# Four attention stages of one kernel: 32-row mask products, an earlier bias sum, 128-column weight loads and scores issued in turn with the transposed scores

**Trace summary.** How to read it: one execution, slowest core, us unless ns; L and a number is a source line. 1 busy time by engine, 2 the same in 40 slices (tenths; PEclk the granted TensorE clock), 3 DMA queues, 4 the chain that set the end, 5 groups by cost and what they waited for, 6 DMA issues and landing times. The chain is left out here.

```text
span 2713.4 us, 85246 instructions
## 1 busy us (share of the span) xinstructions
PE 2295.9 (85%) x32277; PEld 1704.8 (63%) x32279; DVE 1772.2 (65%) x3804; ACT 1653.9 (61%) x2423; POOL 632.6 (23%) x682
## 2 busy tenths in 40 slices
PE   2999988999999999979999453699999776999976
PEld 1777765766666666757777322476666565777754
DVE  5676667677676767746666698354544486667778
ACT  1666667887778778846556358354444453667642
POOL 2333320000000000023333022323222055334315
PEclk9999998999999999979989775799999898999989
DMA  5111100000000000001111000111010000111101
GB/s 204 47 46 60 45 32 31 2 2 2 2 2 1 2 2 1 2 31 54 53 45 49 13 0 0 38 40 48 33 48 32 17 0 9 55 59 60 51 19 54
DMA packets 79004, 87.69 MB, mean 32 GB/s; under 512 B 9008, under 2 KB 74544, under 8 KB 77744
## 3 DMA queue, kind: packets, MB, share of 16 engines
q1 hardware_dynamic: 78768, 84.16, 8.8%
HBM read 14.92 MB, written 4.19 MB: 7 GB/s over the span
## 5 line engine op out<-in xcount | busy, mean ns | idle before, releaser
L667 DVE TENSOR_REDUCE att_top<-bank 128x8 bf16<-128x960 f32 x512 | 591.5, 1155 | 482.3 <-PE bank L400 267.1
L611 ACT ACTIVATE att_probs<-bank 120x1024 f32<-120x1024 f32 x384 | 393.4, 1025 | 378.8 <-PE bank L444 378.8
L1067 DVE SCALAR_TENSOR_TENSOR moe_h_part<-moe_hid,moe_h_part 128x1024 f16<-128x1024 f32 x256 | 311.4, 1224 | 216.8 <-ACT moe_h_part L983 216.3
L921 PEld LDWEIGHTS bank<-moe_w_part,moe_h_part 128*128 128x128 f16 x6144 | 356.6, 98 | 60.6 <-DVE moe_h_part L1067 29.6
L921 PE MATMUL bank<-moe_w_part,moe_h_part 128*128 128x128 f16 x6144 | 370.6, 219 | 26.2 <-DVE moe_h_part L1067 22.5
L910 PE MATMUL bank<-moe_x_part,moe_w_part 128*128 128x512 f16 x1536 | 363.2, 387 | 15.7 <-issue 14.5
L974 ACT ACTIVATE moe_hid<-bank 128x512 f32<-128x512 f32 x512 | 295.7, 595 | 128.1 <-PE bank L910 122.1
L444 PE MATMUL bank<-neg_ident,att_top 128*120 128x128 bf16 x4096 | 342.9, 228 | 4.2 <-issue 4.2
L444 PEld LDWEIGHTS bank<-neg_ident,att_top 128*120 128x120 bf16 x4096 | 286.8, 137 | 54.3 <-issue 6.0
L458 PE MATMUL bank<-att_probs,att_v_pad 120*32 120x128 f32 x8192 | 279.1, 277 | 1.0 <-ACT att_probs L611 1.0
L983 ACT ACTIVATE moe_h_part<-moe_hid 128x1024 f16<-128x1024 f32 x256 | 270.1, 1055 | 4.1
(11 more groups left out here) (215 smaller groups left out, 3404.3 us busy)
## 6 DMA issues: line engine op xcount, KB each, us to landing
att_q_stack<-att_q_part SPq DMA_DIRECT2D x256, 128.0 KB, 2.1
att_k_stack<-att_k_part SPq DMA_DIRECT2D x256, 120.0 KB, 2.1
x_res<-in_x SPq DMA_DIRECT2D x4, 1024.0 KB, 8.7
out<-x_res SPq DMA_DIRECT2D x16, 256.0 KB, 2.0
ctxT<-in_ctx SPq DMA_DIRECT2D x2, 1920.0 KB, 22.7
pack_sb<-in_pack SPq DMA_DIRECT2D x1, 2123.0 KB, 16.6
w_sb<-in_w SPq DMA_DIRECT2D x1, 2048.0 KB, 29.1
moe_w<-in_w SPq DMA_DIRECT2D x8, 256.0 KB, 4.3
```

What stands on the lines that cost most here:

```text
L611: last = a.activation(o, i, ACT.Exp, scale=LIFT ** -2)
L667: v.tensor_reduce(top[u % 2][:], S[:, :, 0:GK].rearrange("p g (j k) -> p g j k", j=PART), AX.X, ALU.max)\
L921: last = t.matmul(Y[e % 2][:, b * D:(b + 1) * D], h_part[e % 2][:, h, c, b * P:(b + 1) * P], w2_part[:, e, w, c, :], start=c == 0 and k == ...
L1067: return v.scalar_tensor_tensor(out=out, in0=full, scalar=lift, in1=hi, op0=ALU.mult, op1=ALU.subtract)
```

**Starting point.**

| | before |
|---|---|
| median of 3 runs (range) | 2711.43 us (2711.29 to 2721.96) |
| profiled execution, its span | 2715.21 us, 2713.4 us |
| TensorE busy with products | 2295.9 us, 85% |
| VectorE, ScalarE, GpSimd busy | 1772.2 us, 1653.9 us, 632.6 us |
| second attention, 1300 to 1400 us | 39 maxima, granted clock 0.92 |
| third attention, 1900 to 2000 us | 30 maxima, granted clock 0.97 |
| fourth attention, 2400 to 2500 us | 44 maxima, granted clock 1.00 |

**Reference program.**

```python
x = x + _L0_xattn_ref(_layernorm(x), ctx, lens, ...)      # masked by lengths, projected
x = x + _L0_ffn_ref(_layernorm(x), ...)
x = x + _L1_xattn_ref(_layernorm(x), ctx, ctx, ...)       # no mask, no projection
x = x + _L1_ffn_ref(_layernorm(x), ...)
x = x + _L2_xattn_ref(_layernorm(x), ctx, ctx, mask, ...) # mask, projected
x = x + _L2_ffn_ref(_layernorm(x), ...)
x = x + _L3_xattn_ref(_layernorm(x), ctx, ...)            # no mask, projected
x = x + _L3_ffn_ref(_layernorm(x), ...)

# _L2_xattn_ref; mask is (1, 1, 128, 120), shared by batches and heads
logits = jnp.einsum('bhqd,bhkd->bhqk', qh, kh) * inv_sqrt_dk
logits = logits + mask * -1000000000.0
attn = jax.nn.softmax(logits, axis=-1)
out = jnp.einsum('bhqk,bhkd->bhqd', attn, vh)
return out @ wo + bo
```

**Patch.**

- Setup keeps the mask, less its lowest value in each row, in two layouts cut into blocks of 32 rows (`mask2_less`, `mask2_turned`), from four more loads, a few more VectorE operations and four products.
- In the third attention each step's four products over 128 rows become 16 products over 32 rows and up to 128 columns, in the bands that the scores use, those for the scores in turn with those for the transposed scores.
- In all attentions the scores of step u + 1 are issued in pairs, in turn with the transposed scores of step u, behind the waits for the maxima and for the exponential of step u - 1.
- The weights of the transposed scores and of the subtraction have 128 columns in place of 120; `k_stack` is padded by eight zero columns.
- GpSimd forms x plus the bias before it splits the queries of the next group, no longer after the layer norm.

```diff
+                def scores_and_shifted(n, u, par, u_ahead, par_ahead):
+                    pe.wait_ge(maxed, STEPS * n + u + 1)
+                    wait(pe, exps, STEPS * n + u)
+                    apart(pe, C)
+                    for j in range(PART):
+                        for gg in range(2):
+                            last = score(u_ahead, par_ahead, gg, j)
+                        if masked != "mask" and j == PART - 1:
+                            last.then_inc(scores, 1)
+                        for gg in range(2):
+                            shift(u, par, gg, j)
-                def mask_scores():
-                    for gg in range(2):
-                        last = t.matmul(S[:, gg, 0:GK], C.neg_big[:], C.mask2_less[:].unsqueeze(1).to_broadcast([P, PART, TK]),
-                                        start=False, stop=True)
-                    last.then_inc(scores, 1)
+                def mask_scores(half, gg, i):
+                    first = 32 * (2 * half + gg)
+                    rows, keys = slice(first, first + 32), slice(32 * i, min(32 * i + 32, TK))
+                    n = keys.stop - keys.start
+                    return t.matmul(S[:, gg, 0:GK].rearrange("p (j k) -> p j k", j=PART)[:, :, keys], C.mask2_turned[rows, i, :],
+                                    C.neg_big[rows, first:first + n].unsqueeze(1).to_broadcast([32, PART, n]),
+                                    start=False, stop=i == PART - 1)
-                def mask_shifted():
-                    for gg in range(2):
-                        t.matmul(T[0:TK, gg, :], C.mask2_less[:], C.neg_big[:].unsqueeze(1).to_broadcast([P, PART, P]),
-                                 start=False, stop=False)
+                def mask_shifted(half, gg, i):
+                    first = 32 * (2 * half + gg)
+                    rows = slice(first, first + 32)
+                    t.matmul(T[:, gg, :].rearrange("k (j q) -> k j q", j=PART)[:, :, 32 * i:32 * i + 32], C.mask2_less[rows, i, :],
+                             C.neg_big[rows, rows].unsqueeze(1).to_broadcast([32, PART, 32]), start=False, stop=False)
+                def mask(u, ahead, here):
+                    for i in range(PART):
+                        for gg in range(2):
+                            if ahead:
+                                last = mask_scores((u + 1) % 2, gg, i)
+                        for gg in range(2):
+                            if here:
+                                mask_shifted(u % 2, gg, i)
+                    if ahead:
+                        last.then_inc(scores, 1)
...
-                    t.matmul(T[0:TK, gg, j * P:(j + 1) * P], k_stack[par][rows, j, b * TK:(b + 1) * TK],
+                    t.matmul(T[:, gg, j * P:(j + 1) * P], k_stack[par][rows, j, b * TK:b * TK + P],
...
-                            last = t.matmul(T[0:TK, gg, j * P:(j + 1) * P], top[u % 2][:, gg, j:j + 1].to_broadcast([P, TK]),
+                            last = t.matmul(T[:, gg, j * P:(j + 1) * P], top[u % 2][:, gg, j:j + 1].to_broadcast([P, P]),
...
                         if u + 1 < STEPS:
-                            pe.wait_ge(maxed, STEPS * n + u + 1)
-                            scores_of(u + 1, par)
+                            scores_and_shifted(n, u, par, u + 1, par)
                         elif not last_group:
-                            pe.wait_ge(maxed, STEPS * n + u + 1)
                             stacks_ready(n + 1)
-                            scores_of(0, 1 - par)
-                        shifted_scores(n, u, par)
+                            scores_and_shifted(n, u, par, 0, 1 - par)
+                        else:
+                            shifted_scores(n, u, par)
                         if masked == "mask":
-                            if u + 1 < STEPS or not last_group:
-                                mask_scores()
-                            mask_shifted()
+                            mask(u, u + 1 < STEPS or not last_group, True)
...
                         context(n + 1)
+                    bias(n, par)
+                    if not last_group:
                         split(n + 1, q_full, q_part, q_read, q_stacked, q_hi, q_split)
                     if not (isinstance(n, int) and n + 2 >= NG):
                         layer_norm(n + 2)
-                    bias(n, par)
```

More of the change, by code:

```diff
@@ L188, in setup @@
         mask_f = ph.sb("mask_f", [P, TK])
+        mask_g = ph.sb("mask_g", [P, PART, TK])
+        mask_copies = ph.sb("mask_copies", [P, PART, PART, 32], BF16)
         lowest = ph.sb("lowest", [P, 1])
+        lowest_g = ph.sb("lowest_g", [P, PART])
         ones = ph.sb("ones", [P, P])
@@ L202, in _ @@
                 sp.dma_start(mask_f[:], A["mask"]).then_inc(mask_in, 16)
+                for g in range(PART):
+                    sp.dma_start(mask_g[32 * g:32 * g + 32, :, :], A["mask"].rearrange("(i r) k -> r i k", i=PART)).then_inc(mask_in, 16)
                 for k in range(nx):
@@ L224, in _ @@
                 ch(nc.gpsimd.memset(ones[:], 1.0))
+                ch(nc.gpsimd.memset(C.mask2_less[:, :, TK:], 0.0))
+                ch(nc.gpsimd.memset(mask_copies[:], 0.0))
                 ch(nc.gpsimd.iota(C.key_row[:], pattern=[[1, TK]], base=0, channel_multiplier=0,
@@ L252, in _ @@
                 ch(v.tensor_tensor(C.lens[:], lens[:], len0[:], ALU.max))
-                dve.wait_ge(mask_in, 16)
+                dve.wait_ge(mask_in, 16 * (1 + PART))
                 ch(v.tensor_reduce(lowest[:], mask_f[:], AX.X, ALU.min))
-                ch(v.tensor_scalar(C.mask2_less[:], mask_f[:], lowest[:], None, ALU.subtract))
+                for i in range(PART):
+                    n = min(32, TK - 32 * i)
+                    last = v.tensor_scalar(mask_copies[:, i, :, 0:n], mask_f[:, 32 * i:32 * i + n].unsqueeze(1).to_broadcast([P, PART, n]),
+                                           lowest[:], None, ALU.subtract)
+                ch(last)
+                ch(v.tensor_reduce(lowest_g[:], mask_g[:], AX.X, ALU.min))
+                ch(v.tensor_tensor(C.mask2_less[:, :, 0:TK], mask_g[:], lowest_g[:].unsqueeze(2).to_broadcast([P, PART, TK]),
+                                   ALU.subtract))
                 dve.wait_ge(pack_in, 16)
@@ L315, in _ @@
                 pe.wait_ge(psum_read, 3 + 8)
-                t.matmul(C.bank[7][:, 128:256], ones[:], diag[:], start=True, stop=True).then_inc(psum_ready, 1)
+                t.matmul(C.bank[7][:, 128:256], ones[:], diag[:], start=True, stop=True)
+                for i in range(PART):
+                    last = t.matmul(C.bank[5][:, i * P:(i + 1) * P], mask_copies[:, i, :, :].rearrange("p g r -> p (g r)"), C.neg_ident[:],
+                                    start=True, stop=True)
+                last.then_inc(psum_ready, 1)
             @block.scalar
@@ L330, in _ @@
                 a.activation(C.down_scale[:], C.bank[7][:, 128:256], ACT.Copy).then_inc(psum_read, 1)
-                act.wait_ge(psum_read, 13)
+                a.activation(C.mask2_turned[:].rearrange("p i q -> p (i q)"), C.bank[5][:, :], ACT.Copy, scale=-1.0).then_inc(psum_read, 1)
+                act.wait_ge(psum_read, 14)
 STEPS = 2 * GB
@@ L356, in attention @@
         q_stack = [ph.sb(f"q_stack{i}", [P, PART, GT], F16) for i in range(2)]
-        k_stack = [ph.sb(f"k_stack{i}", [P, PART, GK], F16) for i in range(2)]
+        k_stack = [ph.sb(f"k_stack{i}", [P, PART, GK + P - TK], F16) for i in range(2)]
         ctx = ph.sb("ctx", [P, GK])
@@ L376, in attention @@
          q_stacked, k_stacked, ctx_ready, scores, maxed, shifted, exps, weighed,
-         sums_read, turned, inv_ready, normed, hT_psum, headsT_ready, out_psum, added, xb_ready, padded, mask_ready, k_masked) = (
+         sums_read, turned, inv_ready, normed, hT_psum, headsT_ready, out_psum, added, xb_ready, padded, mask_ready, k_masked, k_padded) = (
              ph.sem(name) for name in (
@@ L381, in attention @@
                  "maxed", "shifted", "exps", "weighed", "sums_read", "turned", "inv_ready", "normed",
-                 "hT_psum", "headsT_ready", "out_psum", "added", "xb_ready", "padded", "mask_ready", "k_masked"))
+                 "hT_psum", "headsT_ready", "out_psum", "added", "xb_ready", "padded", "mask_ready", "k_masked", "k_padded"))
         with nc.Block() as block:
@@ L509, in values @@
                     last.then_inc(v_psum, 1)
+                pe.wait_ge(k_padded, 2)
                 turn_x(0)
@@ L519, in _ @@
                 if masked == "mask":
-                    mask_scores()
+                    mask(-1, True, False)
                 def group(n, par, first, last_group):
@@ L754, in _ @@
                 for i in range(2):
+                    g.memset(k_stack[i][:, :, GK:], 0.0).then_inc(k_padded, 1)
+                for i in range(2):
                     g.memset(v_pad[i][:], 0.0).then_inc(padded, 1)
@@ L825, in restack @@
                     for p in range(PART):
```

(5 more changed lines are left out.)

**After the run.** Change in run time: -4.4%.

The changed kernel takes 2594.41 us (median, 2590.97 to 2597.44) beside 2713.84 us of the kernel before: a ratio of 0.9555 with a 95% interval of 0.953 to 0.958, some 119 us less. The two profiled executions, of 2713.4 and 2591.9 us, differ by 121.5 us.

A forecast was written before the change was run, and what follows sets the result against it. TensorE's queue was taken to bound the attention stages, the loop from one exponential to the next close behind. Savings of 64 + 35 + 20 less 5 us setup made 114 us: 2600 us expected, 2560 to 2650.

The forecast's parts named there:

- Third attention, forecast 64 us: Third attention: 16 side-by-side mask products take 0.3 to 0.4 us instead of 0.84 us; 0.5 us for each of 128 steps.
- The forecast's floor of about 2.6 us: Third attention's exponential loop then limits a step: 0.65 us to the exponential, 1.03 us for it, 0.7 us for products, short handover.
- Second attention, forecast 35 us: Second attention: earlier bias ends VectorE's wait for x plus bias; a group falls from 20.4 to about 18.2 us, 16 groups.
- 128-column loads and taking turns, forecast 20 us together: Where TensorE or the loop sets the pace: some 0.04 us spared a step, 20 us in 512 steps.
- Setup, forecast 5 us: Setup ahead of the attentions: the change adds about 5 us.
- The way to a slower time: All four stages: mask products not overlapping, later scores putting the maximum on the loop; about 2830 us, slower given 0.03.

**Why the prediction was right.**

The forecast was 2600 us (2560 to 2650) from 2711; measured were 2594 us. The main cause is that TensorE's products over 32 rows run side by side in different bands of the array: the mask of a step in the third attention takes 0.34 us as 16 products in four bands, where four products over 128 rows took 0.84 us. With the same 16 products spread over all 128 rows, which takes the overlap away and leaves their number, columns and order as they are, they took 0.88 us and the kernel 2671 us instead of 2594, 77 us longer. Two smaller causes, the earlier bias sum and the 128-column loads, add to it, and a gap at the edge of TensorE's loop takes something back.

- **Third attention, forecast 64 us, measured 61.0 us (451.1 to 390.1).** The sum was right, but by two deviations that nearly cancel, which is luck. The steps fell by more than the 0.5 us of the forecast, from 3.10 to 2.51 us: 0.59 us in each of 127 steps, 75 us. Of that, 0.53 us is the mask (steps of 3.04 us with the mask alone put back into four products) and some 0.055 us the 128-column loads. The forecast's floor of about 2.6 us, the chain from one exponential to the next, holds to 0.1 us (its 32 score and mask products, put at 0.7 us, take 0.56 us), but it binds only in every second step: there the scores start 0.10 us after the exponential's end (1873.78 to 1873.88 us), and in the others TensorE is still at work until 0.19 to 0.49 us after it. What the forecast left out is the gap of TensorE at the edges of its loop over two groups, where it branches back five times in the stage. Before, the five edges cost 22 us over the usual steps; now they cost 37 us, so 15 us were given back. With the mask alone put back the gap vanished altogether, which is why that kernel was only 31 us slower (2625.7 us) and why the parts, undone one by one, do not add up to the whole.
- **What the gap is.** When nothing but the place of the third attention's loop was moved, by 160 increments of a semaphore that nothing reads, the kernel before lost its gap (the steps at the edges, 4.4 to 7.2 us long, fell to 2.9 and 3.3 us). Moved by 90, a loop of as many instructions (1389) with the mask in four products, which had had no gap, got one of 29 us in all. Its instruction queue went from no packet to 9 in each pass; the changed kernel has 10, and its TensorE goes on at the edge only after one has come in (branch at 1854.90 us, packet from 1855.86 to 1857.15, next product at 1858.94). So the gap is the wait for a loop that is fetched again in each pass, with the lower clock behind it (0.5 for 6.8 us from 1860.9 us), and for a loop of 1389 instructions its place decides whether it is. The Trainium skill's page "Runtime: NRT & Kernel Launch", section "Instruction fetch mechanics", has instructions refilled in blocks of 16 KiB (256 instructions), and a stall where a taken branch leads out of the window of two pages that is in hand. The stall at the loop's branch and the packets of 16,384 bytes agree; the two pages do not, since a loop of 1389 instructions ran pass after pass with no packet at all. The changed kernel's loop has 1757 instructions and has the gap; whether its length or its place brings it there is not shown, as no other place was tried for it.
- **Second attention, forecast 35 us and its share of the loads, measured 41.8 us.** In 300 us before, VectorE's sum waited 31.8 us for x plus bias and TensorE 24.2 us for the maximum behind it; both waits came back when the bias was put last again (31.0 and 27.5 us), and this stage took 30.4 us more, against the 35 us of the forecast. The granted clock of a stretch of 100 us went with it: 0.92 before, 1.00 after, 0.91 with the bias last. In the trace of before it is 0.5 for 3.4 us once in each group of 20.5 us, behind a wait of TensorE of some 1.6 us. The loads are worth 6.3 us here and the turns 5.1 us.
- **128-column loads and taking turns, forecast 20 us together (0.04 us a step), measured 27.6 us and nothing.** The loads alone undone cost 27.6 us, 0.055 us a step. A load of 128 columns takes 98 ns where one of 120 takes 133 ns. The Trainium skill's page "TensorE: Matmul & The Clock Gate", section "Weight-path perf modes", says that a weight of 128 columns that is not FP32 gets the fast load; these two medians agree. The turns alone undone (the scores all together and ahead of the wait for the exponential again) left 2592.3 us, the same within the intervals. The bands overlapped before wherever TensorE was behind: in the step at 2445.63 us the two sorts of scores run side by side in the trace, 0.39 us for 16. The turns help the first, second and fourth attention by 2.8 to 5.1 us each, and the third is 10.4 us shorter without them, because its edges then cost 24 us in place of 37 us. The forecast mis-sized the loads by a quarter and lumped the turns in with them.
- **Setup, forecast 5 us, measured 4.3 us.** Four more loads ahead of x put its first statistics 1.5 us later, and VectorE's mask operations grew by some 2 us; the rest is a longer wait ahead of the first layer norm.
- **The way to a slower time did not come about.** It needed small mask products that do not overlap and maxima that come too late. The small products did overlap, and TensorE waits 6.1 us for the maxima in 300 us of the second attention, against 24.2 us before.

**What to carry to other kernels.**

Cutting a product into small ones gained nothing here by itself (0.88 us against 0.84 us); it gained where the pieces stood in different bands of rows (0.34 us). Before cutting one, see in the trace whether neighbours use other bands, and price the cut by a group that already overlaps. A part that is worth much by the step can look small when it is undone alone (67 us by the steps here, 31 us by the time), if its undoing also changes whether the loop is fetched again: compare steps away from the loop's edges, and look at the edges and the instruction queue by themselves. A late operation on an idle engine is found in the waits of the engine that reads it, and its worth includes the clock that the gap costs.

**What the runs showed of the hardware.**

- Two loops of 1389 instructions of TensorE each ran without a gap in one place and with gaps of 3 to 7 us an edge in another, with no other change than increments of a semaphore ahead of them (22 us and 29 us over five edges, and none). With a gap, 8 to 10 instruction packets of 16,384 bytes move in each pass; without one, none.
- Increments of a semaphore on TensorE's queue, back to back, are not free: 160 of them ran from 1703.7 to 1728.2 us, 0.15 us each, and moved the third attention's first product by 17.1 us. 16 in a pass, one in each step between products, cost nothing that can be measured (2625.73 and 2625.74 us).
- Bf16 weights of 120 columns load slower than those of 128 (133 ns and 98 ns).
